# First attention of a vision tower: its chunks placed among the token layers' units instead of behind them

**Profile.** The page is one execution under the profiler, slowest core; times in us unless marked ns, Lnnn a source line. Parts: engine busy times, 40 slices in busy tenths (PEclk is TensorE's granted clock), DMA queues, the critical chain, the costliest instruction groups (busy, mean ns, idle before and its releaser), DMA issues.

```text
span 2350.4 us, 44327 instructions
## 1 busy us (share of the span) xinstructions
PE 2218.5 (94%) x15424; PEld 1674.6 (71%) x15424; DVE 1612.9 (69%) x2735; ACT 1142.4 (49%) x2223; POOL 521.2 (22%) x559
## 2 busy tenths in 40 slices
PE   6999999999999999999999999888998899999697
PEld 4777777777777777777777777445555776776465
DVE  5666666666666666666666667346666788998566
ACT  3555555555555555555555554225664344444465
POOL 3100000000000000000000000005776366666533
PEclk9999999999999999999999999558999799999799
DMA  3000000000000000000000000000000000000000
GB/s 94 4 3 2 3 3 3 2 3 3 3 1 3 3 3 1 3 3 3 1 3 3 2 0 0 0 0 1 1 0 1 1 2 2 1 2 1 1 8 13
DMA packets 31434, 10.89 MB, mean 5 GB/s; under 512 B 28610, under 2 KB 30338, under 8 KB 31106
## 3 DMA queue, kind: packets, MB, share of 16 engines
q1 hardware_dynamic: 31362, 9.88, 1.8%
HBM read 8.83 MB, written 1.05 MB: 4 GB/s over the span
## 4 chain that ended last, share of the span: by engine, by line
PE 66%; issue 15%; DVE 9%; POOL 6%; ACT 3%; SPq 0%; POOLq 0%; DVEq 0%; DMA 0%; ACTq 0%
PE bank L865 21%; PE bank L858 14%; PE bank L860 14%; PE bank L850 7%; PE bank L842 2%; DVE rope_s L2116 1%; PE bank L1035 1%; DVE p_max L2060 1%; DVE p_sum L2077 1%; DVE zT L2113 1%; DVE p_sc L2067 1%; POOL p_sc L669 1%; POOL zT L669 1%; POOL q_rms L714 1%; PE bank L1180 1%
## 5 line engine op out<-in xcount | busy, mean ns | idle before, releaser
L1818 DVE SCALAR_TENSOR_TENSOR prod_bd<-bank,neg_b,abar 128x450 f32<-128x450 f32 x684 | 468.7, 685 | 402.3 <-PE bank L865 388.2
L1386 ACT ACTIVATE ah_sb<-bank 128x450 f32<-128x450 f32 x684 | 373.9, 547 | 654.8 <-PE bank L860 654.8
L865 PE MATMUL bank<-ah_sb,w_s 128*128 128x450 f32 x1368 | 627.4, 540 | 0.0
L858 PEld LDWEIGHTS bank<-mix,h_sb 128*128 128x128 f32 x2736 | 468.7, 189 | 197.9 <-issue 184.3
L858 PE MATMUL bank<-mix,h_sb 128*128 128x150 f32 x2736 | 576.2, 291 | 0.7 <-ACT h_sb L1382 0.7
L860 PE MATMUL bank<-mix,h_sb 97*128 97x150 f32 x2736 | 573.6, 290 | 0.0
L1382 ACT ACTIVATE h_sb<-bank 128x512 f32<-128x512 f32 (+1 forms) x684 | 406.5, 595 | 61.2 <-PE bank L850 24.2
L860 PEld LDWEIGHTS bank<-mix,h_sb 97*128 97x128 f32 x2736 | 435.1, 190 | 0.0
L850 PE MATMUL bank<-w_hl,y_hl 128*128 128x512 f32 (+1 forms) x684 | 424.9, 622 | 7.2 <-DVE y_hl L1810 7.2
L1827 DVE TENSOR_REDUCE sT<-prod_bd 128x900 f32 (+1 forms) x342 | 372.6, 1090 | 49.6 <-DVE prod_bd L1818 20.0
L564 POOL COPY pT<-p_sc 75x144 f32<-75x144 f32 x172 | 52.0, 330 | 1332.2 <-PE bank L842 959.6
(11 more groups left out here) (342 smaller groups left out, 2748.5 us busy)
## 6 DMA issues: line engine op xcount, KB each, us to landing
p_sc<-in_x_dram SPq DMA_DIRECT2D x42, 84.4 KB, 2.8
lat_w<-in_lat_w_dram SPq DMA_DIRECT2D x1, 1024.0 KB, 5.1
vw<-in_q_w_dram SPq DMA_DIRECT2D x1, 1024.0 KB, 5.6
out_dram<-hN SPq DMA_DIRECT2D x8, 128.0 KB, 1.9
rows<-in_rows_dram SPq DMA_DIRECT2D x1, 516.0 KB, 3.6
pT<-in_w_blocks_dram SPq DMA_DIRECT2D x1, 512.0 KB
vw<-in_e_w_dram SPq DMA_DIRECT2D x1, 512.0 KB, 5.2
wo_w<-in_wo_w_dram SPq DMA_DIRECT2D x1, 256.0 KB, 5.7
```

The costliest lines, as they stand in the source:

```text
L858: nc.tensor.matmul(ah_ps[pair][:, at:at + 2 * V], h0_sb[:, k % 2, 0, chans], mix[:, 0], start=(q == 0), stop=False, skip_group_check=True)
L865: nc.tensor.matmul(z_ps[pair][:, 0:PAIR_V], w1_s[:], ah_sb[:, pair, :], start=True, stop=True).then_inc(z_done, 1)
L1386: nc.scalar.activation(ah_sb[:, pair, :], ah_ps[pair][:, 0:PAIR_V], ACT.Copy).then_inc(ah_ready, 1)
L1818: vec.scalar_tensor_tensor(prod[:, k % 2, pair].rearrange("p (j v) -> p j v", v=V), z_ps[pair][:, 0:PAIR_V].rearrange("p (j v) -> p j v", ...
```

**Timings so far.**

- median time: 2353.03 us
- profiled execution: time / span: 2352.64 / 2350.4 us
- busy share PE / DVE / ACT / POOL: 94% / 69% / 49% / 22%
- mean granted TensorE clock: 0.954
- token units: 342
- start of the score products of three successive chunks in the attention stage: 1549.50, 1564.46, 1579.50 us

**Computes.**

```
def layer(x, A, W, b, g, be, m, v, relu):
    x = einsum('btvc,co->btvo', x, W)
    x = einsum('uv,btvo->btuo', A, x) + b
    x = (x - m) * (g * rsqrt(v + EPS)) + be
    return relu(x) if relu else x
h = layer2(layer1(layer0(x))).mean(axis=2)          # token layers
Q, K, V = h @ Wq + bq, h @ Wk + bk, h @ Wv + bv     # first attention
att = softmax(Q @ K^T / sqrt(64)) @ V
h = layernorm(h + att)
h = layernorm(h + lattice_ffn(h))                   # top 6 of 64 experts
...                                                 # second attention, expert FFN
```

**Change tried.** Each chunk takes a range of 64 positions of every stream, so the input is read in the order chunk, stream, position, and chunk c is complete after position 64 (c + 1) of the streams. The attention of chunks 0 to 6 is cut into pieces, and the pieces of each chunk stand after successive units of two token groups, on all engines, all in bank 7. Queries and keys come from one product of 128 rows, the values by four products of 128 tokens, and the residual tokens from four products beside the output's. GpSimd forms the chunk's sums and most of the layer norm. The preparation of the last expert weights, the gate of chunk 0 and its transposes stand beside the eight groups before the last one. The last chunk's pieces stand in lattice step 0, in bank 1. The loops over groups become seven loops with unrolled groups between them.

```diff
-        LATER_IN = 16 * (len(LATER) + 1)
+        LATER_IN = 16 * (len(LATER) + 2)
...
+        att_ps, last_ps = bank[7], bank[1]
+        def att_pair(c):
+            return -(-((SEQ * (c + 1) - 1) // GROUP_POS) // 2)
+        GATE_PAIR = att_pair(CHUNKS - 2) + 1
+        def chunk_tokens(c):
+            return sT[:].rearrange("p (s k t) -> p k s t", s=GROUP, k=CHUNKS)[:, c]
...
-            positions = t["x"].rearrange("v (s n) -> v s n", s=GROUP)
+            positions = t["x"].rearrange("v (k s n) -> v k s n", k=CHUNKS, s=GROUP)
             def load_x(n, par, count=LOAD_POS):
-                sp.dma_start(x_t[:, par, :, 0:count * C0],
-                             positions[:, :, bass.ds(n * (LOAD_POS * C0), count * C0)]).then_inc(x_in[par], 16)
+                split = HALF if (n * LOAD_POS + HALF) % SEQ == 0 or count < LOAD_POS else 2 * HALF
+                for at, end in ((0, split), (split, count)):
+                    k, t0 = divmod(n * LOAD_POS + at, SEQ)
+                    sp.dma_start(x_t[:, par, :, at * C0:end * C0],
+                                 positions[:, k, :, t0 * C0:(t0 + end - at) * C0]).then_inc(x_in[par], 16)
...
@@ gpsimd
+            def chunk_sums(c, units):
+                pool.wait_ge(s_ready, units)
+                ...
+                pool.tensor_tensor(s_chunk[:].rearrange("p (s t) -> p s t", s=GROUP), chunk_tokens(c),
+                                   over_chunk(s_corr[:]), ALU.add).then_inc(sT_copied, 1)
+            def att_biases(c):
+                pool.wait_ge(att_o_read, c + 1)
+                pool.tensor_tensor(res[:], res[:], per_block(att_bias[:]), ALU.add).then_inc(att_biased, 1)
+            def att_centre(c):
+                ...
+                pool.tensor_tensor(xsq[:], xc[:], xc[:], ALU.mult).then_inc(att_squared, 1)
+            def att_norm(c):
+                ...
+                pool.tensor_tensor(hN_chunk(c), xc[:], per_block(ln_rstd[:]), ALU.mult).then_inc(hN_ready, 1)
@@ tensor
                     layer1(0)
+                    if beside:
+                        beside(k)
...
-                mm(bank[2][0:D, :], att_w[:, 0:D], hT[:], start=True, stop=True)
-                mm(bank[3][0:D, :], att_w[:, D:2 * D], hT[:], start=True, stop=True).then_inc(att_qk_done, 1)
+                mm(ps[:], att_w[:, 0:2 * D], hT[:], start=True, stop=True).then_inc(att_qk_done, 1)
...
+            def att_out(c, ps):
+                pe.wait_ge(att_eT_ready, c + 1)
+                for j in range(CHUNK_BLOCKS):
+                    mm(ps[:, CT // 2 + j * D:CT // 2 + (j + 1) * D], s_chunk[:, j * P:(j + 1) * P], w2_s[:], ...)
+                for b2 in range(CB):
+                    mm(ps[at:at + SEQ, ...], eT[:, b2 // 2, at:at + SEQ], v_sb[:, b2], ...)
+            def att_unit(c, v, ps):
+                if v == 0: tokens_T(c, ps)
+                if v == 1: queries_keys(c, ps)
+                if v == 2: att_values(c, ps)
+                if v == 3: att_scores(c, ps)
+                if v == 5: att_weights_T(c, ps)
+                if v == 6: att_out(c, ps)
+            def gate_unit(v):
+                if v == 3: lattice_T(0, att_ps)
+                if v == 6: folds(att_ps); gate(0, 0, att_ps)
+                if v == 2 * UNITS + 6: scores_T(0, att_ps)
-            with pe.Fori(0, GROUPS // 2 - 1) as i:
-                group(i * 2 + 1, 1)
-                group(i * 2 + 2, 0)
+            at = 0
+            for c in range(CHUNKS - 1):
+                pair = att_pair(c)
+                with pe.Fori(at, pair) as i:
+                    group(i * 2 + 1, 1)
+                    group(i * 2 + 2, 0)
+                pe.wait_ge(later_in, LATER_IN)
+                for h in range(2):
+                    group(2 * pair + 1 + h, 1 - h, beside=lambda k: att_unit(c, h * UNITS + k, att_ps))
+                at = pair + 1
+            for g in range(2 * GATE_PAIR + 1, GROUPS - 1):
+                group(g, g % 2, beside=lambda k: gate_unit((g - 2 * GATE_PAIR - 1) * UNITS + k))
...
+            def last_chunk(i):          # in lattice step 0, c = CHUNKS - 1, bank 1
+                i == 1: tokens_T   i == 3: queries_keys   i == 5: att_values
+                i == 7: att_scores   i == 10: att_weights_T   i == 12: att_out
@@ scalar: copies and the exponential after units 0, 1, 2, 4 and 5 of the eight
@@ vector: att_max before unit 4, att_sum before unit 6, att_divide before unit 7, att_mean and att_var a chunk later
```

More of the change, by code:

```diff
@@ L70 @@
 BIAS_ROW = GROUP * C0
[L73 removed]
+N_LAT, N_ROT, N_GELU = 20, 56, 34
 A_GELU, P_LAT, P_GELU = 8, 8, 4
@@ L527, in _ @@
                 sp.dma_start(b2_raw[n * TERM:n * TERM + EXPERTS1], b2_rows).then_inc(b2_in, 16)
+            sp.dma_start(key_bias[D:P], t["cols64"][0:D]).then_inc(later_in, 16)
             for name, tile in LATER:
                 sp.dma_start(tile, t[name]).then_inc(later_in, 16)
[L530 to L535, removed]
+            for n in range(2, LOADS):
+                sp.wait_ge(x_copied, 2 * n - 2)
+                load_x(n, n % 2, LOAD_POS if n < LOADS - 1 else LAST_POS)
             for n in range(CHUNKS):
@@ L612, in _ @@
             copy_x(7, 1, 1, 3)
[L613 to L617, removed]
+            pool.wait_ge(weights_ready, 1)
+            order(pool.tensor_tensor(att_bias[:], rows_b[:, 4, 0:D], row("bv"), ALU.add))
             def ln_root(n):
@@ L622, in ln_root @@
                                    ALU.pow).then_inc(ln_rstd_ready, 1)
[L624 to L628, removed]
+            def chunk_sums(c, units):
+                pool.wait_ge(s_ready, units)
+                if c == 0:
+                    pool.wait_ge(w1_ready, 1)
+                after(pool, att_o_done, c)
+                pool.tensor_tensor(s_chunk[:].rearrange("p (s t) -> p s t", s=GROUP), chunk_tokens(c),
[4 more added lines that the diff above has]
+            def att_centre(c):
+                pool.wait_ge(att_summed, c + 1)
+                order(pool.tensor_scalar(ln_neg[:], ln_mean[:], -1.0 / D, None, ALU.mult))
+                order.wait()
+                order(pool.tensor_tensor(xc[:], res[:], per_block(ln_neg[:]), ALU.add))
+                order.wait()
+                pool.tensor_tensor(xsq[:], xc[:], xc[:], ALU.mult).then_inc(att_squared, 1)
+            def att_norm(c):
+                pool.wait_ge(ln_var_ready, c + 1)
+                order(pool.tensor_scalar(ln_var[:], ln_var[:], 1.0 / D, EPS_LN, ALU.mult, ALU.add))
+                order.wait()
+                pool.tensor_tensor(ln_rstd[:], ln_var[:], half_neg[:, 0:CHUNK_BLOCKS],
+                                   ALU.pow).then_inc(ln_rstd_ready, 1)
+                pool.wait_ge(ln_rstd_ready, c + 1)
+                pool.tensor_tensor(hN_chunk(c), xc[:], per_block(ln_rstd[:]), ALU.mult).then_inc(hN_ready, 1)
             def w_rests(c):
@@ L638, in w_lows, with copies @@
                                    w_terms[:, :, :, 1], ALU.subtract).then_inc(w_low, 1)
+            def copies(start, stop):
+                for g in range(start, min(stop, GROUPS)):
+                    copy_x(g, g % 2, g // 2 % 2, g // 2)
+            at = UNITS + UNITS
+            for c in range(CHUNKS - 1):
+                g = 2 * att_pair(c) + 1
+                copies(at, g + 3)
+                chunk_sums(c, g * UNITS)
+                copies(g + 3, g + 4)
+                if c > 0:
+                    att_centre(c - 1)
+                    att_norm(c - 1)
+                copies(g + 4, g + 5)
+                att_biases(c)
+                at = g + 5
+            copies(at, at + 1)
+            att_centre(CHUNKS - 2)
+            att_norm(CHUNKS - 2)
+            copies(at + 1, at + 3)
+            w_rests(0)
+            w_lows(0)
+            copies(at + 3, GROUPS)
+            chunk_sums(CHUNKS - 1, TOK_UNITS)
             def lat_base(b):
@@ L875, in norms, with group @@
                 return ins
-            def group(g, par, units=UNITS, first=False, more=True):
+            def group(g, par, units=UNITS, first=False, more=True, beside=None):
                 for k in range(units):
@@ L983, in _ @@
[L983 to L992, removed]
+            def att_unit(c, v, ps):
+                if v == 0:
+                    tokens_T(c, ps)
+                if v == 1:
+                    queries_keys(c, ps)
+                if v == 2:
+                    att_values(c, ps)
+                if v == 3:
+                    att_scores(c, ps)
+                if v == 5:
+                    att_weights_T(c, ps)
+                if v == 6:
+                    att_out(c, ps)
@@ L1018, in scores_T @@
                 ins.then_inc(wT_done, 1)
+            def gate_unit(v):
+                if v == 3:
+                    pe.wait_ge(att_o_read, CHUNKS - 1)
+                    lattice_T(0, att_ps)
+                if v == 6:
+                    pe.wait_ge(xT_ready, 1)
+                    folds(att_ps)
+                    gate(0, 0, att_ps)
+                if v == 2 * UNITS + 6:
```

(231 more changed lines are left out.)

264 lines of the change are left out of this document (81 added, 183 removed).

**Outcome.** New time over old: 0.9727, so faster.

The kernel after took 2290.78 us (median of 4) beside 2353.85 us for the kernel before: ratio 0.9727, 95% interval 0.9714 to 0.9741. The span of the profiled execution fell from 2350.4 to 2288.6 us, by 61.8 us. Three of the four executions took 2288.33 to 2290.82 us and the fourth 3710.04 us, at a mean granted clock of 0.554 instead of 0.979 or 0.980; it left no trace, so why is open, and the ratio is that of the other three.

The account below looks back on a forecast made before the run. TensorE bounds the kernel, full in the token stage and without overlap across stages in attention. Terms -135.5 + 36 + 4 + 5 + 7 + 8 - 2 give -77.5 us: 2276 us, between 2260 and 2298.

Parts of the forecast that it names:

- The whole of the 135.5 us leaves the path: Between last token product and first lattice spread: the attention stage, TensorE 82% busy at clock 0.50, goes, minus 135.5 us.
- TensorE's added work counts in full in the token stage, at 5.2 us a chunk: Token units: TensorE has no idle time, so seven chunks' attention products add 36 us.
- The gate and what goes with it, put at 4 us: Token stage: first gate, folds and weight transposes add about 4 us.
- A stall of 0.7 us a chunk for the sums on GpSimd: Token units: chunk's sums end at 1007.3 us, TensorE is free at 1006.7; 5 us in all.
- The 7 us for other waits and unrolled code: Beyond the stalls for the sums, other waits and the unrolled code add 7 us.
- The token stage by all this: Token stage: added products 36 us, gate and preparation 4, stalls for sums 5, other waits and unrolled code 7.
- The last chunk in the lattice at 8 us: First lattice step: last chunk's attention adds 8 us, since TensorE and GpSimd are nearly full there too.
- Full clock at the lattice's start, 2 us back: Lattice start: it begins at full clock, minus 2 us.
- Nothing behind the lattice changes: Behind the lattice: the forecast sum has no term for this part.
- The way to a slower kernel: Token units: TensorE's waits drop its clock to 0.50, units beside seven chunks take twice as long, 2510 us; slower 0.03.

**Why the prediction was right in direction and range, and 16 us too hopeful.**

Forecast were 77.5 us less, 2276 us, between 2260 and 2298; measured were 2290.8 us, and a span shorter by 61.8 us. The main cause of the gain: the 135.5 us between the last token product and the first lattice product are gone, in which TensorE ran at a mean granted clock of 0.51 with waits at each chunk, and seven of the eight chunks now cost TensorE little more than their own products at clock 1.00 (6.98 us a chunk instead of 15.0 us). With the same new pieces placed behind the units instead, the kernel took 2395.3 us, 104.5 us more than the 2290.8 us of the change and 41 us more than before; so it is the place beside the units that pays, not the new pieces (placed behind, all in one bank, a chunk took 19.3 us at clock 0.50 and hardly overlapped the next). The clock is part of it: with three idle products, which nothing reads, ahead of each of TensorE's waits in the old stage the chunks ran at 1.00, a step took 12.1 us and the kernel 2332.2 us, 22 us less than before; with two instead of three a step took 12.0 us, so it was not the idle products that held it there. The stage there lasted 114.1 us (1464.1 to 1578.2), so of the 81.2 us by which the lattice starts earlier some 21 need only the clock, and some 60 need the overlap. The change gets both.

On TensorE's clock the Trainium skill ("TensorE: Matmul & The Clock Gate", "What's actually happening") says that the gate is set by how busy the array was recently. The runs agree in that three idle products in each gap brought the old stage from 0.50 to 1.00. But the busy share of a stretch does not tell the two apart: it was 82% at 0.50 in the old stage, 93% at 0.50 with one idle product a gap, and 86% at 1.00 with three.

The forecast step by step:
- The whole of the 135.5 us leaves the path: right. The forecast carried the 82% busy that it read in 70 us of it over to all of it; over the whole TensorE was 78% busy (105.2 of 135.4 us).
- TensorE's added work counts in full in the token stage, at 5.2 us a chunk: the rule was right, the size too small. A chunk's products take 6.25 us, nearly 8 us more in seven chunks than the 36 us forecast. The gate and what goes with it, put at 4 us, lengthened the eight groups beside it by 4.3 us.
- A stall of 0.7 us a chunk for the sums on GpSimd: 0.3 us, 2.4 us in all. The 7 us for other waits and unrolled code: no other wait of TensorE is left between 50 us and the end of the tokens. So these two terms were 9.6 us too large. ScalarE and VectorE had slack (18.2 and 19.8 of 33.5 us busy beside chunk 0), and a piece's copy is wanted only a unit later.
- The token stage by all this: 52 us more were forecast, 54.3 measured. That these are so close is luck: the products were forecast too small and the waits too large by nearly as much, and 2.9 of the 54.3 us arose in the first group, ahead of every piece (below).
- The last chunk in the lattice at 8 us: this is the step that failed. Steps 0 and 1 grew by 12.6 and 2.8 us, and against a kernel without that chunk by 15.0 and 2.9. The forecast counted TensorE's and GpSimd's work only, both called nearly full; GpSimd was not (148.5 of the old lattice's 211.9 us busy, 70%), and what cost was a wait. In ten of a step's sixteen pairs TensorE can go on only when ScalarE has copied that pair's spread. ScalarE's copy of the chunk's piece stood ahead of such a spread copy in its queue and itself waited for TensorE's piece at the end of the pair before, so both engines stood in turn: ScalarE 2.95 us, TensorE 2.19 us at one such place. With ScalarE's copies one pair later step 0 fell from 38.4 to 29.9 us and the kernel took 2281.9 us; what is left over the 23.4 us that step 0 takes without the chunk, 6.5 us, is close to the 6.25 us of the chunk's own products.
- Full clock at the lattice's start, 2 us back: it came and was lost again. The first 10 us of the lattice ran at 1.00 (the first 22.6 us of the old one at 0.83), and without the last chunk step 0 took 23.4 us, 2.4 less than before. With the last chunk's gaps the clock fell in step 0, to 0.85 and then 0.66 in stretches of 5 us. With ScalarE's copies later it stayed at 1.00.
- Nothing behind the lattice changes: it took 3.2 us more (542.3 instead of 539.1). The code there was not changed and TensorE's busy time is the same (476.0 and 476.1 us); its granted clock reads 0.92 over the stretch instead of 0.93. Four executions of one kernel here differ by 2.5 to 6 us, and nineteen of the kernel before by 10 us, so this is not shown to be the change's.

The misses add up: 2.3 us in the tokens, 10.2 in the lattice, 3.2 behind it, from -77.5 to -61.8 us. The way to a slower kernel, a clock of 0.50 beside the attention, did not arise in the profiled execution: TensorE was 33.17 of 33.50 us busy there at 1.00.

The 2.8 us of step 1 are a wait too. GpSimd finishes the last chunk's layer norm there before it forms `x_tok`, for which VectorE stood 3.25 us; behind that VectorE made a spread's multiply late, for which TensorE stood 1.50 us. All of TensorE's waits in the step are 4.6 us with the last chunk and 2.0 us without it, and its busy time is nearly the same (24.5 and 24.1 us). No run moved the norm alone.

**What to carry to other kernels.**

Work that runs as a chain of short steps over several engines is best cut into pieces beside a stage that keeps TensorE full: here a chunk's cost fell from 15.0 to 6.98 us, with 6.25 us of its own products, where each copy was wanted only a whole unit later. Where a stage has a tight loop between two engines, put the piece on the second engine one slot later than on the first, since a wait at the head of an in-order queue stops both (38.4 us against 29.9 us for the step here). Before crediting a gain to overlap, see what the clock alone gives.

**What the runs showed of the hardware.**

- In the old attention stage TensorE stood in each step of 15 us at three places, 0.9 us each between 1500 and 1560 us and 2.3 us at most before that, and was 82% busy. The granted clock was 0.61 up to 1480 us and 0.50 from there to the stage's end. With three idle products ahead of each of a step's six waits it was 1.00 from 1480 to 1560 us, at 86% busy between 1500 and 1530 us (four executions within 3.5 us of each other), with one 0.50 at 93% busy. The shares at the two clocks can't be set side by side: the same two-record product of 512 columns took 1.91 us at 0.50 and 1.02 us at 1.00.
- In between, the same program can come out either way: with two idle products ahead of each wait, four of ten executions took 2328.5 to 2333.8 us and six 2348.0 to 2357.8, with mean granted clocks of 0.977 to 0.978 and 0.960 to 0.967.
- The first token group took 2.9 us longer in the trace after than before (second group opened at 49.77 instead of 46.88 us): products ran at about double duration up to 36.0 us instead of 30.7, though the granted clock of both reads 1.00 from 30 us on. The kernel with ScalarE's copies later, the same up to there, opened it at 47.12 us; of all eight traces five opened it at 46.75 to 47.12 us and three at 49.07 to 49.77. The Trainium skill ("TensorE: Matmul & The Clock Gate", "What's actually happening") says that the number of products at the lower clock differs from run to run; these traces agree, if the doubled durations are taken for it.
